# One transformer layer on eight cores: in the projections five PSUM banks for matmul groups, one for turned tiles, and tiles turned in two halves

## The diff under test

Matmul groups go round five banks instead of four. The PSUM tile of the turns shrinks from 2,048 bf16 (two banks) to 1,024 (one), so a tile is turned in two halves of 8 transposes: the first behind group n of `turn_at`, the second behind group n+1, each with a copy of its own. A half waits for the copy of the half before it. Tiles 4 to 7 are taken at groups 0, 2, 4, 6 instead of 0, 1, 2, 3, and the first groups of block 1 come after 10 groups of block 0 instead of 8.

```diff
-    SKEW = 8
+    SKEW = 10
...
-    take = {t: 4 + t for t in range(4)}
+    take = {2 * t: 4 + t for t in range(4)}
...
-    turn_at = {n + (3 if n < 4 else 6): g for n, g in take.items()}
+    turn_at = {n + (3 if n < 8 else 6): g for n, g in take.items()}
...
-        mm_ps = [enter(nc.psum_tensor(f"pr_ps{i}", [128, 512], F32)) for i in range(4)]
+        mm_ps = [enter(nc.psum_tensor(f"pr_ps{i}", [128, 512], F32)) for i in range(5)]
...
-        tr_ps = enter(nc.psum_tensor("trp_ps", [128, 2048], BF16))
+        tr_ps = enter(nc.psum_tensor("trp_ps", [128, 1024], BF16))
...
-                def turn(g):
-                    if g:
-                        pe.wait_ge(*tr_ev.at(2 * g))
-                    for c in range(DCN):
-                        tr = pe.transpose(tr_ps[:, c * 128:(c + 1) * 128], xn[:, c * 128:(c + 1) * 128], C["ident_b"][:])
-                        if c == 0:
-                            tr._wait_ge(*xn_d.at(g + 1))
+                def turn(g, hh):
+
+                    if g or hh:
+                        pe.wait_ge(*tr_ev.at(2 * g + hh))
+                    if hh == 0:
+                        pe.wait_ge(*xn_d.at(g + 1))
+                    for c in range(8):
+                        tr = pe.transpose(tr_ps[:, c * 128:(c + 1) * 128], xn[:, (hh * 8 + c) * 128:(hh * 8 + c + 1) * 128], C["ident_b"][:])
                     tr.then_inc(*tr_mm.one())
...
-                    if n >= 4:
-                        if kinds[n - 4] != "v":
-                            pe.wait_ge(*ev.at(dve_n[n - 3]))
-                        if kinds[n - 4] in ("kl", "ql", "v"):
-                            pe.wait_ge(*sqd.at(act_n[n - 3]))
+                    if n >= 5:
+                        if kinds[n - 5] != "v":
+                            pe.wait_ge(*ev.at(dve_n[n - 4]))
+                        if kinds[n - 5] in ("kl", "ql", "v"):
+                            pe.wait_ge(*sqd.at(act_n[n - 4]))
...
-                    o = mm_ps[n & 3][:]
+                    o = mm_ps[n % 5][:]
...
+                    if n - 1 in turn_at:
+                        turn(turn_at[n - 1], 1)
                     if n in turn_at:
-                        turn(turn_at[n])
+                        turn(turn_at[n], 0)
...
# scalar queue, behind the work of group n
                     if n in take:
                         rstd(take[n])
+                    if n - 1 in turn_at:
+                        copy_lnT(turn_at[n - 1], 1)
                     if n in turn_at:
-                        copy_lnT(turn_at[n])
+                        copy_lnT(turn_at[n], 0)
...
# vector queue
                 def normalise(g):
                     v = mv[g & 1]
                     if g:
-                        dve.wait_ge(*tr_mm.at(g))
+                        dve.wait_ge(*tr_mm.at(2 * g))
```

More of the change, by code:

```diff
@@ L339, in _ @@
                 for g in range(4):
-                    turn(g)
+                    for hh in range(2):
+                        turn(g, hh)
                 for n, (kind, b, f) in enumerate(groups):
-                    if n >= 4:
-                        if kinds[n - 4] != "v":
-                            pe.wait_ge(*ev.at(dve_n[n - 3]))
-                        if kinds[n - 4] in ("kl", "ql", "v"):
-                            pe.wait_ge(*sqd.at(act_n[n - 3]))
+                    if n >= 5:
[3 more added lines that the diff above has]
+                            pe.wait_ge(*sqd.at(act_n[n - 4]))
                     if b == 0 and kind in ("kl", "kr"):
@@ L403, in rstd, with copy_lnT @@
                     act.activation(v[:, 2:3], v[:, 2:3], AF.Exp, scale=-0.5)._wait_ge(*lnx.at(2 * g + 1)).then_inc(*lnx.one())
-                def copy_lnT(g):
+                def copy_lnT(g, hh):
                     b, t = divmod(g, 4)
-                    for hh in range(2):
-                        act.activation(lnT[b & 1][:].rearrange("p (c t) -> p c t", c=DCN)[:, hh * 8:(hh + 1) * 8, t * 128:(t + 1) * 128],
-                                       tr_ps[:].rearrange("p (c t) -> p c t", c=DCN)[:, hh * 8:(hh + 1) * 8, :], AF.Copy)._wait_ge(*tr_mm.at(g + 1)).then_inc(*tr_ev.one())
+                    act.activation(lnT[b & 1][:].rearrange("p (c t) -> p c t", c=DCN)[:, hh * 8:(hh + 1) * 8, t * 128:(t + 1) * 128],
+                                   tr_ps[:].rearrange("p (c t) -> p c t", c=8), AF.Copy)._wait_ge(*tr_mm.at(2 * g + hh + 1)).then_inc(*tr_ev.one())
                 def n_of_square(n, back):
@@ L432, in _ @@
                     if g:
-                        copy_lnT(g - 1)
-                copy_lnT(3)
+                        for hh in range(2):
+                            copy_lnT(g - 1, hh)
+                for hh in range(2):
+                    copy_lnT(3, hh)
                 for n, (kind, b, f) in enumerate(groups):
@@ L450, in _ @@
                             act.wait_ge(*ss_mm.at(x - 1))
-                        act.activation(sq[x & 1][:], mm_ps[n & 3][:], AF.Square)._wait_ge(*ev.at(dve_n[n + 1])).then_inc(*sqd.one())
+                        act.activation(sq[x & 1][:], mm_ps[n % 5][:], AF.Square)._wait_ge(*ev.at(dve_n[n + 1])).then_inc(*sqd.one())
                     elif kind in NORMED:
@@ L471, in _ @@
                             act.wait_ge(*v_out[s & 1].after(2 * b + s // 2))
-                        act.activation(vst[s & 1][:, q * 512:(q + 1) * 512], mm_ps[n & 3][:], AF.Copy, scale=rtok[:, s:s + 1])._wait_ge(*mm.at(n + 1)).then_inc(*sqd.one())
+                        act.activation(vst[s & 1][:, q * 512:(q + 1) * 512], mm_ps[n % 5][:], AF.Copy, scale=rtok[:, s:s + 1])._wait_ge(*mm.at(n + 1)).then_inc(*sqd.one())
                     if n in take:
                         rstd(take[n])
+                    if n - 1 in turn_at:
+                        copy_lnT(turn_at[n - 1], 1)
                     if n in turn_at:
-                        copy_lnT(turn_at[n])
+                        copy_lnT(turn_at[n], 0)
                 act.activation(cb[:, 0:OWN], cb[:, 0:OWN], AF.Ln)._wait_ge(*cb_d.at(3)).then_inc(*cbx.one())
```

## The program it belongs to

```python
x = x + attn(layernorm(x), ...)      # then x + ffn(layernorm(x), ...)
# in attn:
q = rmsnorm(h @ q_a_w, q_a_ln_w) @ q_b_w              # 2048 -> 1536 -> 16 heads x 192
kv_raw = h @ kv_a_w                                   # 2048 -> 512 + 16 x 64
kv_latent = rmsnorm(kv_raw[..., :512], kv_a_ln_w)
k_rope = kv_raw[..., 512:]
kv = kv_latent @ kv_b_w                               # 512 -> 16 x (128 + 128): k_nope, v
```

## The kernel as it stood

| | |
|---|---|
| time, median of 3 runs | 4173.07 us (4169.34 to 4699.0) |
| profiled execution: time | 4170.56 us |
| profiled execution: span of the slowest core | 4169.0 us (cores 4152.6 to 4169.0) |
| TensorE busy (PE) | 3942.1 us, 95% |
| VectorE busy (DVE) | 1327.6 us, 32% |
| ScalarE busy (ACT) | 1446.1 us, 35% |
| TensorE busy in 0 to 100 us | 29.5 us |
| TensorE busy in 100 to 200 us | 73.7 us, granted clock 0.86 |
| TensorE busy in 0 to 1300 us | 1129.0 us |

### One profiled run, no edit

The page is one execution under the profiler, slowest core; times in us unless marked ns, Lnnn a source line. Parts: engine busy times, 40 slices in busy tenths (PEclk is TensorE's granted clock), DMA queues, the critical chain, the costliest instruction groups (busy, mean ns, idle before and its releaser), DMA issues. The chain is left out here.

```text
span 4169.0 us, 56514 instructions; the slowest of 8 cores (4152.6 to 4169.0 us)
## 1 busy us (share of the span) xinstructions
PE 3942.1 (95%) x22365; PEld 1964.4 (47%) x22365; DVE 1327.6 (32%) x2352; ACT 1446.1 (35%) x1930; POOL 109.3 (3%) x208
## 2 busy tenths in 40 slices
PE   3799998898998999999999899999999999999999
PEld 1344444443445666666544444444444444444444
DVE  3123334342222111221266322222222226633410
ACT  1233333442225888888633322222222222000000
POOL 1000000000000000000000000000000000000000
PEclk9899999999999999999999999999999999999999
DMA  9422334434414332333343244344443343777764
GB/s 195 102 68 86 100 93 123 117 110 119 118 65 122 78 81 77 92 90 77 80 153 122 55 80 80 73 78 80 80 82 69 78 80 98 246 237 250 256 215 169
DMA packets 239862, 476.79 MB, mean 114 GB/s; under 512 B 88123, under 2 KB 160759, under 8 KB 221239
## 3 DMA queue, kind: packets, MB, share of 16 engines
q1 hardware_dynamic: 186743, 254.00, 19.5%
q0 software_dynamic: 27520, 126.89, 17.0%
q10 hardware_dynamic: 25344, 92.29, 6.6%
HBM read 458.42 MB, written 141.56 MB: 144 GB/s over the span
## 5 line engine op out<-in xcount | busy, mean ns | idle before, releaser
L671 ACT ACTIVATE probs<-sc_ps,negc 128x1024 bf16<-128x1024 f32 (+3 forms) x640 | 626.4, 986 | 141.6 <-PE sc_ps L693 136.0
L1041 PE MATMUL f_ps<-X,w_sb 128*128 128x512 bf16 x2816 | 640.1, 381 | 2.4 <-PEq L795 2.4
L1047 PE MATMUL f_ps<-X,w_sb 128*128 128x512 bf16 x2816 | 636.5, 379 | 0.0
L692 PE MATMUL sc_ps<-qTn,kTn 128*128 128x512 bf16 (+3 forms) x1280 | 434.2, 347 | 17.0 <-DMA qTr<-qT_s 7.6
L1041 PEld LDWEIGHTS f_ps<-X,w_sb 128*128 128x128 bf16 x2816 | 276.5, 98 | 338.2 <-issue 9.6
L693 PE MATMUL sc_ps<-qTr,kTr 128*128 128x512 bf16 (+3 forms) x1280 | 434.4, 348 | 0.0
L1047 PEld LDWEIGHTS f_ps<-X,w_sb 128*128 128x128 bf16 x2816 | 275.5, 98 | 332.3
L364 PE MATMUL pr_ps<-lnT,kvaw_sb 128*128 128x512 bf16 x1536 | 354.9, 384 | 17.3 <-ACT lnT L408 8.6
L712 PE MATMUL av_ps<-v,probs 128*128 128x129 bf16 x4352 | 350.9, 220 | 0.3 <-DVE probs L737 0.2
L712 PEld LDWEIGHTS av_ps<-v,probs 128*128 128x128 bf16 x4352 | 293.8, 98 | 117.1 <-issue 0.8
L1131 DVE TENSOR_TENSOR g_t<-u_t,f_ps 128x512 bf16<-128x512 f32 x176 | 121.0, 687 | 700.8 <-PE f_ps L1047 700.7
(11 more groups left out here) (155 smaller groups left out, 3305.2 us busy)
## 6 DMA issues: line engine op xcount, KB each, us to landing
ow_sb<-w_s ACTq DMA_DIRECT2D x176, 512.0 KB, 5.0
w_sb<-w POOLq DMA_DIRECT2D x44, 1024.0 KB, 10.7
x_all<-x_nat SPq DMA_DIRECT2D x32, 1024.0 KB, 6.6
g_s<-g_t SPq DMA_DIRECT2D x176, 128.0 KB, 1.7
w_s<-w2w POOLq DMA_DIRECT2D x44, 512.0 KB, 12.7
gl<-g_s POOLq DMA_DIRECT2D x44, 512.0 KB, 6.7
kTn_s<-kst SPq DMA_DIRECT2D x128, 128.0 KB, 2.2
v_s<-vst SPq DMA_DIRECT2D x32, 512.0 KB, 4.7
```

Of the source, the lines that this page charges most:

```text
L671: act.activation(probs[s % NPR][:].rearrange("p (c n) -> p c n", c=2)[:, :, 0:N], sc_ps[s & 1][:].rearrange("p (c n) -> p c n", c=2)[:, :, ...
L692: pe.matmul(o, kTn[e][:, k], qTn[e][:, q], start=True, stop=False, skip_group_check=True)
L1041: mm = pe.matmul(ps[2 * (n % 3)][:], w[:, dc * 128:(dc + 1) * 128], X[:, dc * MYT + b * 512:dc * MYT + (b + 1) * 512], start=(dc == 0), st ...
L1047: mm = pe.matmul(ps[2 * (n % 3) + 1][:], w[:, 2048 + dc * 128:2048 + (dc + 1) * 128], X[:, dc * MYT + b * 512:dc * MYT + (b + 1) * 512], s ...
```

## Forecast, written ahead of the run

The projections, the first 1,300 us, were taken as bound by TensorE, so only its idle time there could be won. Sum: -20 + 2 - 25 + 27 = -16 us, 4157 us; 8 in 10 between 4130 and 4180.

## On the chip

The kernel now needs 2.4% more time.

The changed kernel takes 4273.06 us (median of 4 runs, 4264.1 to 4896.7), the kernel before 4171.2 us. The ratio is 1.0239, 95% interval 1.02 to 1.0278: about 100 us slower.

What follows compares the result with a forecast made beforehand.

Steps and rivals of the forecast that it cites:

- The new wait: Second half of each tile's turn waits for ScalarE's copy of the first: about 1.1 us for each of 24 tiles, +27 us.
- The bank waits: TensorE's two waits for evictions of four groups before, 20.8 and 8.5 us; five banks should remove about 25 us.
- The start: TensorE's losses from 66 to 146 us: spreading tiles 4 to 7 over eight groups gives -20 us.
- the first turns: Prologue, now turn, copy, turn, copy through one bank: gives back 2 us.
- The way to the other side: Strongest slower case: bank waits move one group on, new wait comes in full, start gains nothing; about 4200 us.
- The later phases: The phases after the projections, 2,870 us, stay as they are.

## Review

### Why the prediction was wrong

Forecast were 4157 us, 16 us less than before, and one chance in a hundred for a slowdown of over 2%; measured were 4273.06 us, 1.0239 times the kernel before. The main cause: TensorE now waits 108.1 us, in 24 tiles, at the second half of a turn until ScalarE has copied the first half out of the only turn bank, and ScalarE is late because VectorE in front of it stands for a k store that is issued behind a 1 MB load. The kind of wait was foreseen; how long it lasts, and why, was not.

- **The new wait: right in kind, wrong by four times. This is the step that failed.** The prediction said that TensorE would need the one turn bank again after a group of only four matmuls, before ScalarE had copied the first half, and put it at 1.1 us for each of 24 tiles, 27 us. It is 108.1 us, 4.5 us a tile, up to 7.05. The 1.1 us came from the last tile of the trace before. The last two tiles are those behind which no further x tile is loaded, and there the figure was right: the changed kernel waits 1.14 us in each. In the other 22 it waits 4.8 us on average, since VectorE stands behind a k store which stands behind the load; in the trace before this was a row of its own, 110.5 us in 20 waits of up to 7.9 us. ScalarE's copy is behind VectorE's results in its own order, so the store's delay lands on the copy, and with one bank on TensorE. That this costs the time is shown twice. With two turn banks and four for the groups, all else of the change kept, the wait disappears and the kernel takes 4178.2 us (one run). With the changed kernel's load issued three groups later, behind the stores, the wait is 32.2 us, 1.14 us in 18 of the 24 tiles, and four of five runs take 4144 to 4149 us.
- **The clock was left out of the sum.** The stretch with the 24 tiles grew by 98.9 us. Of these, 36.6 are not waiting but slower matmuls: granted clock 0.91 instead of 0.99 over the stretch. The rows around one wait are shown below.
- **The bank waits: removed, but not by the fifth bank.** The prediction gave five banks 25 us. Both waits for an eviction (29.3 us) did vanish, and with them all of the 45.8 us that TensorE had been idle in the stretch. With four banks and the rest of the change kept, the larger one vanished as well and the time was the same (ratio to the kernel before 1.0223 against 1.0239): TensorE now stands at the turn, and by the time it goes on the evictions are done. The wait was moved forward, not saved.
- **The start: -18 us forecast, +1.9 us measured.** The prediction gave -20 us for the spread tiles and +2 for the first turns, with 18 of 38 idle us left. From 66 us to the first kn group TensorE was idle 39.0 us before and 36.6 after. Before, VectorE waited 27.7 us for x tiles between 66 and 150 us. After, it no longer does; it waits 42.0 us in 5 waits for the ql_s stores (66 to 160 us, core 1; 9.5 us in 2 before), again the one for the other:

```profile
103.20 0.75 DVE L532 TENSOR_SCALAR qst<-pr_ps,gq_sb 128x512 bf16<-128x512 f32 x1
...
119.79 0.75 DVE L532 TENSOR_SCALAR qst<-pr_ps,gq_sb 128x512 bf16<-128x512 f32 x1 [12.98 <-DMA ql_s<-qst]
```

  The issues of SyncE in that stretch, core 1 after: the x load at 103.36, and the store that VectorE waits for behind it.

```profile
103.36 0.33 SPq L230 DMA_DIRECT2D x_all<-x_nat  x1
103.73 3.63 SPq L254 DMA_DIRECT2D ql_s<-qst  x2
```

  The load just ahead is not all of it. The store that the first of the five waits is for was issued at 73.03, 5 us before the next load and 10 us behind the last one, and gave its buffer back at 83.63. From 66 to 136 us the DMA engines were busy all the time in both traces. Between 66 and 146 us three quarters of their time went to GpSimd's weight loads, and a store of 128 KB took 13.2 us to land in the median (11.9 before). The prediction reckoned with slow landings of the x tiles and not of the stores. This is read from the traces; the start was not tried alone. In three kernels more that have it, the first kn group begins at 222.7, 223.3 and 226.9 us, 224.2 before, so it won 20 us in none. The first turns, 2 us in the sum, cost 0.5: the first matmul behind them begins at 66.91 us instead of 66.40.
- **The way to the other side.** It was 4200 us, from bank waits that move on and a start that gains nothing. The start did gain nothing, but the larger part came from the wait that the sum had already counted, at a quarter of its size.
- **The later phases** take 2.2 us less on core 1, where no change was forecast.

On core 1 the sum is then +1.9 for the start, +108.1 for the new wait, -45.8 for the idle time that went, +36.6 for the slower matmuls and -2.2 behind: 98.6 us, where -18, +27, -25 and nothing for the clock had been forecast.

What stays open is what the kernel before won when only its x load was issued three groups later: 50 us, where its bank waits were 29.3. Its stretch from the first kn group to the last turn became 42.5 us shorter, with 17.9 us idle (45.8 before) and a granted clock of 1.00 (0.99 before); 28 us of it are idle time, and the rest was not taken apart further.

### What to carry to other kernels

A buffer that is written, copied and written again needs as much slack as its copier's whole queue can be late, and not as the copy takes. Price it at a typical place, with what stands in the copier's queue and behind which store that stands, and never at the last turn of a loop, where the next loads are missing (1.14 us there, 4.8 elsewhere). A bank taken from a place where it hid a delay of up to 8 us and given to one where the waits were 1 us and less on average is a loss; here the cheap repair was to issue a 1 MB load behind the 128 KB stores that the next buffers wait for (50 us off the kernel before, with no bank moved).

### What the runs showed of the hardware

A store of 128 KB (kTn_s) lands 2.0 us after its issue in the median of the page after. Where a 1 MB load had been issued 0.4 us ahead on the same queue, VectorE got its buffer back 8.4 us after the store's issue in the tile with the longest wait (656.03 to 664.44; a weight load of GpSimd was under way too) and 5.7 us after it in the tile before (632.68 to 638.39). Moving that load alone took VectorE's wait for these stores from 132.7 us to 6.9. The Trainium skill, "DMA: Bandwidth & Descriptors", section "Queues, rings and completion order", says that on each SDMA engine descriptors of one ring are consumed in ring order; the trace agrees, with those 5.7 and 8.4 us beside 2.0.

TensorE's clock in the changed kernel, core 1, around the longest wait at a second half. The columns are the stretch and its length, then busy us (instructions) of TensorE, its weight loads, VectorE, ScalarE and GpSimd, then the granted clock, the DMA share and GB/s:

```profile
658.00:660.40 2.40, 2.40 (x18) 1.13 (x15) 0.00 (x0) 0.00 (x0) 0.00 (x0) 1.00 1.03 199
660.40:667.40 7.00, 0.01 (x1) 0.00 (x0) 1.29 (x2) 2.23 (x4) 0.00 (x0) 0.78 0.55 210
667.40:671.40 4.00, 3.95 (x16) 1.97 (x17) 0.69 (x1) 1.97 (x3) 0.00 (x0) 0.54 0.02 4
671.40:675.00 3.60, 3.60 (x18) 1.65 (x17) 0.00 (x0) 0.85 (x2) 0.00 (x0) 1.00 0.59 142
```

At full clock (2.4 GHz) up to the wait, it fell during 7 idle us, and the 4 us behind it ran at 0.54, mostly the lower level (1.2 GHz). Four matmuls that take 1.03 us at full clock took 1.91 there. The turn of the second half took 1.01 us behind each of the 22 waits of 4.0 to 7.05 us, and 0.61 behind the two of 1.14. In this tile the turn and the two groups of four behind it took 3.95 us from start to start, where 2.18 is the time at full clock, 1.8 us more. For 22 tiles that makes 39 us as an estimate, beside the 36.6 us of slower work that came with 62.3 us of new idle time. The Trainium skill, "TensorE: Matmul & The Clock Gate", Part 1, says that the throttled clock is the default and that activity releases it; the trace agrees, with 0.54 behind the wait and 1.00 from 671.4 us on.
